# Last chunk of 682 inner units widened to the last 128 of them, in the 8-head layers

## What was changed

The last chunk of inner units becomes units 554 to 681, 128 of them, in place of units 640 to 681. The first 86 of these are also in chunk 4. In the second weights, made on the host, the rows of chunk 5 that belong to these 86 repeated units are zero, so that they count once. All operations on chunk 5 now cover 128 partitions or 128 columns of weights; the second weights are loaded in one transfer and split in one piece in place of two.

```diff
+def first_unit(c):
+
+    return min(c * P, HID - P)
...
-        halves = [[w[:] for w in (w1_raw, *w1)], [w[:, 0:UC - 1, :] for w in (w2_raw, *w2)],
-                  [w[0:tail, UC - 1, :] for w in (w2_raw, *w2)]]
+        halves = [[w[:] for w in (w1_raw, *w1)], [w[:] for w in (w2_raw, *w2)]]
...
-            srcs = [g.w1d[layer].rearrange("(c p) n -> p c n", p=P),
-                    g.w2d[layer][0:WHOLE].rearrange("(c p) n -> p c n", p=P), g.w2d[layer][WHOLE:HID]]
+            srcs = [g.w1d[layer].rearrange("(c p) n -> p c n", p=P), g.w2d[layer].rearrange("(c p) n -> p c n", p=P)]
...
-                        dve.scalar_tensor_tensor(uT[s][0:r, c, :], bank[s][2 * (c % 2)][0:r, :], b1[0:r, 0, c:c + 1], gate[s][0:r, c % 2, :],
+                        dve.scalar_tensor_tensor(uT[s][:, c, :], bank[s][2 * (c % 2)][:], b1[:, 0, c:c + 1], gate[s][:, c % 2, :],
...
-                        dve.tensor_tensor(u_low[s][0:r, c, :], uT[s][0:r, c, :], u_high_part[s][0:r, c, :].bitcast(F32), ALU.subtract)\
+                        dve.tensor_tensor(u_low[s][:, c, :], uT[s][:, c, :], u_high_part[s][:, c, :].bitcast(F32), ALU.subtract)\
...
-                        act.activation(u_high_part[s][0:r, c, :], uT[s][0:r, c, :], ACT.Copy).then_inc(u_high[s], 1)
+                        act.activation(u_high_part[s][:, c, :], uT[s][:, c, :], ACT.Copy).then_inc(u_high[s], 1)
...
-                            act.activation(gate[s][0:r, c % 2, :], bank[s][2 * (c % 2) + 1][0:r, :], ACT.Gelu, bias=b1[0:r, 1, c:c + 1])\
+                            act.activation(gate[s][:, c % 2, :], bank[s][2 * (c % 2) + 1][:], ACT.Gelu, bias=b1[:, 1, c:c + 1])\
...
-                                last = product(bank[s][2 * (c % 2) + i][0:r, :], [w1[a][:, k, i * HID + c * P:i * HID + c * P + r] for a in (1, 0)],
+                                last = product(bank[s][2 * (c % 2) + i][:], [w1[a][:, k, i * HID + first_unit(c):i * HID + first_unit(c) + P] for a in (1, 0)],
...
-                                r = rows(c)
-                                last = product(bank[s][t % 2][:, 0:D], [a[0:r, c, t * P:(t + 1) * P] for a in (u_high_part[s], u_low[s])],
-                                               [w2[a][0:r, c, :] for a in (1, 0)], c == 0, c == UC - 1)
+                                last = product(bank[s][t % 2][:, 0:D], [a[:, c, t * P:(t + 1) * P] for a in (u_high_part[s], u_low[s])],
+                                               [w2[a][:, c, :] for a in (1, 0)], c == 0, c == UC - 1)
...
-    b1 = np.zeros((2, UC * P, 2), np.float32)
-    b1[:, 0:HIDDEN] = a["L1_ffn_b1"].reshape(2, 2, HIDDEN).transpose(0, 2, 1)
+    units = np.concatenate([np.arange(first_unit(c), first_unit(c) + P) for c in range(UC)])
+    b1 = a["L1_ffn_b1"].reshape(2, 2, HIDDEN).transpose(0, 2, 1)[:, units]
+    last = (UC - 1) * P
+    w2 = np.zeros((2, UC * P, D), a["L1_ffn_w2"].dtype)
+    w2[:, 0:last] = a["L1_ffn_w2"][:, 0:last]
+    w2[:, UC * P - (HIDDEN - last):] = a["L1_ffn_w2"][:, last:]
```

More of the change, by code:

```diff
@@ L2264 @@
         "Wqkv1T": a["L1_attn_Wqkv"].T, "Wo1T": a["L1_attn_Wo"].T[head_rows().reshape(NS, D)],
-        "wqkv": a["L1_ffn_wqkv"], "wo": a["L1_ffn_wo"], "w1d": a["L1_ffn_w1"], "w2d": a["L1_ffn_w2"],
+        "wqkv": a["L1_ffn_wqkv"], "wo": a["L1_ffn_wo"], "w1d": a["L1_ffn_w1"], "w2d": w2,
         "b1l": b1.reshape(2, UC, P, 2).transpose(0, 2, 3, 1), "b2l": a["L1_ffn_b2"],
```

## The computation

```python
HID = int(DIM * 4 * 2 / 3)          # 682
...
h = (h - mu) / jnp.sqrt(var + 1e-05) * lg + lb
h = h @ w1 + b1                     # 256 -> 2 * 682
a, g = jnp.split(h, 2, axis=-1)
h = a * jax.nn.gelu(g, approximate=False)
x = x + h @ w2 + b2                 # 682 -> 256
```

## Baseline

| what | value |
|---|---|
| median of 3 runs | 2702.2 us (2699.67 to 2704.85) |
| the profiled execution, its own time | 2705.34 us |
| its span in the trace | 2703.6 us |
| TensorE matmuls busy | 2339.8 us (87% of the span), 15746 matmuls |
| VectorE busy | 1578.7 us (58%) |
| ScalarE busy | 1204.0 us (45%) |
| GpSimd busy | 963.3 us (36%) |
| granted TensorE clock, mean over the span | 0.914 |
| granted TensorE clock, 2679.6 to 2689.6 us (second product of the last trip) | 1.00 |
| TensorE busy in that stretch | 10.00 of 10.00 us |

### Its profile

One profiled execution on the slowest core, in us unless ns is written; L12 is line 12 of the kernel. 1 busy time (PEld: TensorE's weight loads), 2 busy tenths in 40 slices (PEclk: granted clock), 3 DMA queues, 4 the chain that ended last, 5 costly groups with the idle time before them and its releaser, 6 DMA issues.

```text
span 2703.6 us, 45404 instructions
## 1 busy us (share of the span) xinstructions
PE 2339.8 (87%) x15746; PEld 1763.0 (65%) x15746; DVE 1578.7 (58%) x4884; ACT 1204.0 (45%) x3055; POOL 963.3 (36%) x1367
## 2 busy tenths in 40 slices
PE   7999699977887878767898898898887988988988
PEld 4666599965363545435666676686676766866766
DVE  4565422225658576647558558576675585675754
ACT  1121133325746555644625537337345364372362
POOL 2222122214443343324615326235155262462442
PEclk9999699987888878788898999998989989999999
DMA  3232311121010100012000000000010101001000
GB/s 124 94 109 93 104 36 36 39 72 32 3 61 5 48 19 32 2 44 78 2 24 8 17 16 1 17 16 34 24 49 17 32 1 32 16 2 32 16 2 32
DMA packets 75794, 96.24 MB, mean 36 GB/s; under 512 B 6141, under 2 KB 68946, under 8 KB 75314
## 3 DMA queue, kind: packets, MB, share of 16 engines
q1 hardware_dynamic: 70642, 81.72, 9.1%
q0 software_dynamic: 3408, 9.31, 1.3%
q10 hardware_dynamic: 1520, 2.31, 0.2%
HBM read 62.51 MB, written 30.28 MB: 34 GB/s over the span
## 4 chain that ended last, share of the span: by engine, by line
PE 30%; DVE 14%; POOL 4%; issue 3%; ACT 3%; DVEq 0%; POOLq 0%
PE l_bank L1968 6%; PE l_bank L1969 5%; PE l_bank L1970 5%; PE l_bank L2075 4%; POOL l_probs L1613 3%; DVE l_work L1690 3%; DVE l_ss L1671 2%; PE l_bank L2010 2%; PE l_turned L2028 2%; PE l_bank L2044 2%; DVE l_probs L1688 1%; DVE l_probs L1709 1%; PE l_turned L1968 1%; PE l_turned L1970 1%; PE l_turned L1969 1%
## 5 line engine op out<-in xcount | busy, mean ns | idle before, releaser
L1613 POOL TENSOR_SCALAR l_probs<-l_probs,l_rinv 128x256 f32<-128x256 f32 (+1 forms) x512 | 222.0, 451 | 128.1 <-DVE l_rinv L1714 126.9
L1051 DVE CUSTOM_DVE_ANT_0 c_raw<-cbank,c_later 128x256 f32<-128x256 f32 (+3 forms) x512 | 218.7, 487 | 74.6 <-PE cbank L1238 73.9
L1887 ACT ACTIVATE l_probs<-l_probs,l_nmax 128x256 f32<-128x256 f32 (+1 forms) x512 | 238.9, 474 | 0.0
L1154 ACT ACTIVATE c_cprobsT<-cbank 128x384 f32<-128x384 f32 (+1 forms) x384 | 180.9, 525 | 91.7 <-PE cbank L1264 91.6
L1709 DVE CUSTOM_DVE_ANT_0 l_probs<-l_bank,mask 128x256 f32<-128x256 f32 (+1 forms) x512 | 169.1, 387 | 38.0 <-PE l_bank L2010 26.7
L1597 POOL TENSOR_TENSOR l_work<-l_work 128x512 f32<-128x512 f32 x64 | 83.1, 1298 | 272.2 <-DVE l_work L1690 271.3
L953 POOL TENSOR_SCALAR_AFFINE_SELECT c_cprobsT<-c_cprobsT 128x256 f32<-128x256 f32 x256 | 99.1, 409 | 160.9 <-ACT c_cprobsT L1154 158.5
L1933 ACT ACTIVATE l_v<-l_bank,l_b 128x512 f32<-128x512 f32 (+1 forms) x96 | 66.0, 688 | 194.3 <-PE l_bank L1970 194.3
L2010 PE MATMUL l_bank<-l_kT,l_flipped 64*128 64x256 f32 (+1 forms) x1024 | 152.3, 419 | 0.0
L718 PE MATMUL h_bank<-m_xsT,m_w1s 128*128 128x128 f32 x1248 | 148.1, 278 | 0.4 <-issue 0.4
L1968 PE MATMUL l_bank<-l_part,l_w_high 128*128 128x512 f32 (+1 forms) x288 | 123.6, 429 | 25.8 <-DVE l_yT L1780 25.8
(11 more groups left out here) (274 smaller groups left out, 6257.9 us busy)
## 6 DMA issues: line engine op xcount, KB each, us to landing
w<-in_W1T SPq DMA_DIRECT2D x8, 1024.0 KB, 8.0
w<-in_W2T SPq DMA_DIRECT2D x8, 1024.0 KB, 11.4
l_came<-y_d SPq DMA_DIRECT2D x16, 512.0 KB, 4.2
ys_d<-m_y SPq DMA_DIRECT2D x39, 128.0 KB, 1.7
xn_d<-a_prods SPq DMA_DIRECT2D x8, 512.0 KB, 3.5
c_came<-x_d SPq DMA_DIRECT2D x8, 512.0 KB, 4.9
y_d<-c_raw SPq DMA_DIRECT2D x8, 512.0 KB, 3.7
y_d<-l_probs SPq DMA_DIRECT2D x8, 512.0 KB, 2.9
```

What stands on the lines that cost most here:

```text
L1051: last = dve.tensor_tensor_reduce(raw[:, CHUNKS - NS + s, h * 2 * P:h * 2 * P + wide], score_place("scores", u, s)[:, h * 2 * P:h * 2 * P ...
L1154: act.activation(probsT[s][:, c % 2, i, k0:k0 + w], turned_place(j, s)[:, 0:w], ACT.Exp).then_inc(probs_ready[s], 1)
L1613: pool.tensor_scalar(probs[s][:, held(u), h, 0:n], probs[s][:, held(u), h, 0:n], rinv[s][:, u, h:h + 1], 1.0, ALU.mult, ALU.mult)\
L1887: act.activation(probs[s][:, held(u), h, 0:n], probs[s][:, held(u), h, 0:n], ACT.Exp, bias=nmax[s][:, u, h:h + 1], scale=-1.0, accum_out=r ...
```

## Forecast, written ahead of the run

The prediction took TensorE to bound the second product. From 2702.2 us it took 25 us for the row changes (64 x 0.39 us), counting additions as nothing or under 1 us: 2677 us, range 2671 to 2687 us.

## On the chip

Change in run time: -0.99%.

The changed kernel takes 2676.15 us in the median of 4 runs (2671.91 to 2676.98), the kernel before 2701.89 us (2699.67 to 2704.85, 4 runs). The ratio is 0.9901, with a 95% interval of 0.9884 to 0.9918: 25.7 us less, so it is faster by 1.0%.

The account below looks back on a forecast made before the run.

Parts of the forecast that it names:

- TensorE sets the pace there: Second product of the feed-forward part: VectorE waits 105.8 us for TensorE over 64 tiles; nearly all TensorE saves is on the path.
- The size, 0.39 us a tile and 64 tiles, 25 us: Second product: each tile pays two changes of row number, 0.39 us; over 64 tiles 25 us go.
- a change of the number of rows costs TensorE about 0.2 us: Around the 42-row chunk of the second product: any change of row number costs about 0.2 us, twice a tile.
- it is the change and not the 42-row matmul that costs: Second product: matmuls between the changes are no cheaper for having 42 rows; the cost is about 0.2 us a change.
- wider operations on TensorE, VectorE and ScalarE cost nothing: Operations on the last chunk: more partitions or weight columns at the same row lengths, counted as nothing.
- The split of the weights in one piece: GpSimd, twice in the program: 256 columns more in one piece, one piece fewer; under 1 us either way.
- part of the gain may come back as waits at the start of the next trip: Start of the next trip, where VectorE sets the pace: TensorE may wait there; no separate size given.
- The way to a slower kernel: Second product: denser stream halves the clock in two of 8 trips, 17 us more each, about 2711 us; slower: 0.02.

## Looking back

### Why the prediction was right, and where it wasn't

The main cause. The 42-row chunk at the end of each of the 64 tiles of the second product made TensorE change form twice, from 128-row matmuls to a few rows and back, and each change cost it 0.18 us on the path. With 128 rows everywhere the 16 changes a trip are gone, and a trip's second product takes 18.74 us in place of 21.68: 23.4 us over the program, of the 25.7 us by which the median fell. When that product alone was put back to 64 rows, with all else of the change kept, the kernel took 2703.45 us against 2701.64 of the kernel before.

Step by step:

- That TensorE sets the pace there, and that what it saves lies on the path: right. In the second product of the third trip it was busy 18.74 of 18.74 us after the change and 21.68 of 21.68 before, and VectorE still waits for it, 84.3 us in place of 105.8.
- The size, 0.39 us a tile and 64 tiles, 25 us: nearly right. The stage gave 23.4 us, 0.37 us a tile. Part of the small rest is that the change behind the last tile of a stream leads into the turning of the next pair's rows and is cheaper there: from the third trip's last matmul of this product to the next trip's first projection it was 1.05 us before (1785.52 to 1786.57) and is 0.91 us now (1769.09 to 1770.00), 0.14 us and not 0.19. Part is that plain steps are 0.119 us in the first stream of the changed kernel (15 steps from 1751.26 to 1753.05) and were 0.118 before. That the median came within 1 us of the forecast is partly luck: in the traces 3.3 us more come from other stages, which the forecast had not counted (below).
- That "a change of the number of rows costs TensorE about 0.2 us": too wide, and the step that failed. With the last chunk made of 96 rows the number of rows changes as often as before, and the kernel took 2674.94 us, as fast as with 128. With 64 rows the whole gain was gone (2703.45 us). So 64 and 42 rows are another form for TensorE than 128, and 96 are not; where between 64 and 96 the border lies wasn't measured. The time forecast didn't hang on it, since the change goes to 128 rows, but whoever had carried the rule on would have thought padding to 96 rows useless.
- That it is the change and not the 42-row matmul that costs: right. With the 42-row chunks of two tiles back to back, half the changes and as many such matmuls, the second product took 20.28 us a trip and the kernel 2693.65 us; with the three 42-row matmuls of a tile apart, three times the changes, 27.90 us a trip and 2756.32 us in all (one run).
- That wider operations on TensorE, VectorE and ScalarE cost nothing: right. The first product takes 37.59 us in place of 37.54 in the trip looked at, and VectorE and ScalarE are busy as long as before within 1.0 us. The split of the weights in one piece, taken as under 1 us either way, is borne out too: GpSimd is busy 965.7 us in place of 963.3, and the kernel with this split but 64 rows in the second product was at most 0.8 us faster than the one before, by the interval.
- That part of the gain may come back as waits at the start of the next trip: it didn't. From the first projection to the first scores it is 43.1 us in the third trip of both kernels, and within 0.15 us of each other in all eight. Instead 3.3 us more went from the other stages. In the trip looked at, the stretch of shift and normalisation took 11.18 us at a granted clock of 0.88, and 11.47 us at 0.73 before. Attention, that stretch and the first product together took 1111.1 us before, 1107.9 after, 1107.8 with 96 rows in the last chunk, and 1111.0 with 64 rows in the second product alone. So this part came where the second product was short and not from the wider first product. But these are single traces, and in them the clock of that stretch moves between 0.73 and 0.88 from trip to trip in one and the same kernel; why it is the higher one more often after the change is not shown.
- The way to a slower kernel, a clock that gives way under 128 rows throughout: it didn't happen. The granted clock of the second product, with TensorE busy all the time, is 1.00 before and after.

What the chip does at the change is told by the loads of the weights. Between matmuls of one form a load starts together with the matmul ahead of it and is hidden. At the change to 64 rows, in the kernel whose second product was put back to them, it started 0.20 us behind the start of the matmul ahead (1760.48 and 1760.28 us), and together with its own matmul, whose successor then came after 0.23 us (1760.71) and not 0.12. The Trainium skill (TensorEngine Tiling (Array Packing), section Tiling Modes) says that a change of the tiling mode, though not of the tile alone, drains TensorE, and lists modes of 128, 64 and 32 rows. The traces agree with this: 0.18 to 0.19 us at each change to and from 64 or 42 rows, and nothing for 96, more rows than the 64-row mode of that list has. That the engine drains can't be seen in them directly; what they show is the late load and the two long steps.

### What to carry to other kernels

Where a long run of full matmuls holds a short remainder of the contraction, look at the distances between starts more than at the durations: two of 0.2 us in a row of 0.12 were a change of form here. Fill the remainder up (here with units that are computed twice and weighted with zero once), since more rows cost TensorE nothing here (steps of 0.12 us with 42 rows among their like and with 128) and the change did; 96 rows were enough where 64 were not. Where it can't be filled up, put the short pieces of neighbouring tiles back to back: that alone took the kernel before from 2701.64 to 2693.65 us, 8 us of the 26.

### What the runs showed of the hardware

- A change between matmuls of 128 rows and of 64 or 42 costs TensorE 0.18 to 0.19 us at a granted clock of 1.00 with 256 columns streamed, by the length of a trip's second product (18.74 us with no change, 20.28 with 8, 21.68 with 16, 27.90 with 48); between 128 and 96 rows it costs nothing (18.74 us).
- The number of columns of the weights doesn't do this. In the first product of the kernel before, with 512 columns streamed, matmuls with 42 weight columns follow those with 128 at the same step of 0.23 us (at 1753.71 us in the third trip; back to 128 at 1756.51 us), and the stage didn't become faster with 128 (37.54 and 37.59 us).
- Two matmuls pay for one change: the one that enters the new form starts 0.09 us late (steps of 0.20 and 0.21 us for 0.12), and the one behind it another 0.11 us (0.23).
